# Value products one half-chunk later, with float16 weights and low parts in rings of four

## The diff under test

The value products of half-chunk i - 1 are issued in step i, those of the last half-chunk of a batch in the first step of the next. `phi` and `plo` get a fourth buffer, and ScalarE waits for the value products of four half-chunks back. VectorE normalises group 0 in the last step of a batch and group 1 in the first step of the next.

```diff
@@ -62,6 +62,7 @@
     QJ = 4
     ST = H // 2
     SR = 2 * N
+    RING = 4
 
     ctx = ExitStack()
     with ctx:
@@ -172,8 +173,8 @@
         qhi = [early(f"qhi{i}", [E + 1, 2, ROWS], F16) for i in range(2)]
         qlo = [early(f"qlo{i}", [E, 2, ROWS], F16) for i in range(2)]
         prob = [early(f"prob{i}", [KP, HW[0]]) for i in range(3)]
-        phi = [early(f"phi{i}", [KP, HW[0]], F16) for i in range(3)]
-        plo = [early(f"plo{i}", [KP, HW[0]], F16) for i in range(3)]
+        phi = [early(f"phi{i}", [KP, HW[0]], F16) for i in range(RING)]
+        plo = [early(f"plo{i}", [KP, HW[0]], F16) for i in range(RING)]
         mx = early("mx", [P, TILES, GROUPS])
         nmax = early("nmax", [P, TILES], F16)
         rden = early("rden", [P, HALF_TILES[0]])
@@ -701,11 +702,18 @@
                     rows = slice(a * P, (a + 1) * P)
                     o = ACC[g][:, a * P:a * P + E + 1]
 
-                    pe.matmul(o, phi[i % 3][:, rows], hi, start=(c == 0 and a == 0), stop=False, skip_group_check=True)
-                    pe.matmul(o[:, 0:E], phi[i % 3][:, rows], lo, start=False, stop=False, skip_group_check=True)
-                    ins = pe.matmul(o, plo[i % 3][:, rows], hi, start=False, stop=(c == KC - 1),
+                    pe.matmul(o, phi[i % RING][:, rows], hi, start=(c == 0 and a == 0), stop=False, skip_group_check=True)
+                    pe.matmul(o[:, 0:E], phi[i % RING][:, rows], lo, start=False, stop=False, skip_group_check=True)
+                    ins = pe.matmul(o, plo[i % RING][:, rows], hi, start=False, stop=(c == KC - 1),
                                     skip_group_check=True)
                 ins.then_inc(pv_done, 1)
+
+            def weigh_before(b, i):
+
+                if i > 0:
+                    weigh(b, i - 1)
+                elif b > 0:
+                    weigh(b - 1, CHUNKS - 1)
 
             def half(b):
 
@@ -725,11 +733,11 @@
                     n = 0 if last else MAXIMA[b % 2][i]
                     for m in range(n):
                         if m == 1:
-                            weigh(b, i)
+                            weigh_before(b, i)
                         maximum(b + 1, j)
                         j += 1
                     if n < 2:
-                        weigh(b, i)
+                        weigh_before(b, i)
                     prepare(i, "b")
                     if i in TURN[b % 2] and not last:
                         turn_maxima(b + 1, TURN[b % 2].index(i))
@@ -847,6 +855,7 @@
             prep("c0", 1)
             for b in range(B):
                 half(b)
+            weigh(B - 1, CHUNKS - 1)
 
 
             def done(ins):
@@ -1116,8 +1125,8 @@
 
                 wait_low(act, b, i - 3)
                 act.activation(prob[i % 3][:, 0:HW[g]], src, ACT.Exp).then_inc(prob_ready, 1)
-                wait(act, pv_done, CHUNKS * b + i - 2)
-                act.activation(phi[i % 3][:, 0:HW[g]], src, ACT.Exp).then_inc(phi_ready, 1)
+                wait(act, pv_done, CHUNKS * b + i - RING + 1)
+                act.activation(phi[i % RING][:, 0:HW[g]], src, ACT.Exp).then_inc(phi_ready, 1)
 
             def take_maxima(b, g):
                 act.wait_ge(mxT_full, 2 * b + g + 1)
@@ -1318,7 +1327,7 @@
 
                 _, g, _ = chunk(i)
                 dve.wait_ge(phi_ready, CHUNKS * b + i + 1)
-                dve.tensor_tensor(plo[i % 3][:, 0:HW[g]], prob[i % 3][:, 0:HW[g]], phi[i % 3][:, 0:HW[g]],
+                dve.tensor_tensor(plo[i % RING][:, 0:HW[g]], prob[i % 3][:, 0:HW[g]], phi[i % RING][:, 0:HW[g]],
                                   ALU.subtract).then_inc(plo_ready, 1)
 
             def normalise(b, g):
@@ -1342,8 +1351,10 @@
                         low_parts(b, i + 1)
                     elif not last:
                         low_parts(b + 1, 0)
-                    if i >= CHUNKS - 2:
-                        normalise(b, i - CHUNKS + 2)
+                    if i == CHUNKS - 1:
+                        normalise(b, 0)
+                    if i == 0 and b > 0:
+                        normalise(b - 1, 1)
                     for _ in range(0 if last else MAXIMA[b % 2][i]):
                         maximum(b + 1, j)
                         j += 1
@@ -1419,6 +1430,7 @@
             low_parts(0, 0)
             for b in range(B):
                 half(b)
+            normalise(B - 1, 1)
 
 
             n = [0]
```

## The program it belongs to

```python
q = (x @ Wq).reshape(b, lq, H, DK).transpose(0, 2, 1, 3)
kv = (y @ Wkv).reshape(b, lkv, 2, H, DK).transpose(2, 0, 3, 1, 4)
k, v = (kv[0], kv[1])
atten = jax.nn.softmax(jnp.einsum('bhid,bhjd->bhij', q, k) * SCALE, axis=-1)
res = jnp.einsum('bhij,bhjd->bhid', atten, v)
```

## Where the time went without the edit

| | us |
|---|---|
| median of three runs | 731.6 |
| the profiled execution, its own time | 733.55 |
| its span in the profile | 731.8 |
| TensorE matmul busy | 706.4 (97%) |
| VectorE busy | 599.3 (82%) |
| ScalarE busy | 527.1 (72%) |
| mean granted clock of TensorE | 0.995 |
| low parts `plo` on VectorE, 384 of 620 ns | 236.4 |
| maxima on VectorE, 336 of 669 ns | 216.8 |
| both exponentials on ScalarE, 768 of about 545 ns | 419.1 |

### Its profile

The page is one execution under the profiler, slowest core; times in us unless marked ns, Lnnn a source line. Parts: engine busy times, 40 slices in busy tenths (PEclk is TensorE's granted clock), DMA queues, the critical chain, the costliest instruction groups (busy, mean ns, idle before and its releaser), DMA issues.

```text
span 731.8 us, 19410 instructions
## 1 busy us (share of the span) xinstructions
PE 706.4 (97%) x7862; PEld 532.4 (73%) x7862; DVE 599.3 (82%) x1288; ACT 527.1 (72%) x1060; POOL 42.5 (6%) x78
## 2 busy tenths in 40 slices
PE   8889999999999999999999999999999999987897
PEld 5547877787778777777777777777777777555696
DVE  5679989998999899989998999899989885249933
ACT  3547888888888888888888888888788889114321
POOL 1000000000000000000000000000020000113200
PEclk9999999999999999999999999999999999999989
DMA  6200170000000000000000000000000000100001
GB/s 159 86 32 1 37 227 34 2 21 15 33 3 16 18 34 2 13 22 34 2 8 27 34 2 6 29 34 2 2 2 1 2 3 2 32 1 1 1 1 27
DMA packets 9164, 18.40 MB, mean 25 GB/s; under 512 B 1003, under 2 KB 4595, under 8 KB 9076
## 3 DMA queue, kind: packets, MB, share of 16 engines
q1 hardware_dynamic: 8148, 17.00, 7.4%
q10 hardware_dynamic: 928, 0.15, 0.2%
HBM read 16.24 MB, written 0.46 MB: 23 GB/s over the span
## 4 chain that ended last, share of the span: by engine, by line
PE 63%; DVE 28%; ACT 3%; issue 2%; DMA 2%; POOL 0%; SPq 0%; DVEq 0%
DVE mx L1307 13%; DVE plo L1321 8%; PE bank L685 8%; PE bank L686 7%; PE bank L687 7%; PE bank L704 5%; PE bank L706 5%; PE bank L705 5%; PE bank L663 5%; PE bank L882 3%; PE bank L612 2%; PE bank L636 2%; DMA cf<-in_ctx 2%; PE bank L627 2%; PE bank L671 1%
## 5 line engine op out<-in xcount | busy, mean ns | idle before, releaser
L1118 ACT ACTIVATE prob<-bank 125x512 f32<-125x512 f32 (+1 forms) x384 | 209.8, 546 | 77.5 <-PE bank L687 74.6
L1321 DVE TENSOR_TENSOR plo<-prob,phi 125x512 f16<-125x512 f32 (+1 forms) x384 | 236.4, 620 | 32.2 <-ACT phi L1120 28.2
L1307 DVE TENSOR_REDUCE mx<-bank 128x1 f32<-128x500 f32 x336 | 216.8, 669 | 2.4 <-PE bank L663 2.1
L1120 ACT ACTIVATE phi<-bank 125x512 f16<-125x512 f32 (+1 forms) x384 | 209.3, 545 | 0.0
L704 PE MATMUL bank<-cs,phi 125*128 125x97 f16 x1344 | 205.5, 207 | 0.9 <-DVE plo L1321 0.9
L706 PE MATMUL bank<-cs,plo 125*128 125x97 f16 x1344 | 204.6, 206 | 0.0
L705 PE MATMUL bank<-cs,phi 125*128 125x96 f16 x1344 | 204.1, 206 | 0.0
L705 PEld LDWEIGHTS bank<-cs,phi 125*128 125x128 f16 x1344 | 130.7, 97 | 30.6
L704 PEld LDWEIGHTS bank<-cs,phi 125*128 125x128 f16 x1344 | 130.0, 97 | 28.9 <-DVE plo L1321 11.6
L685 PE MATMUL bank<-qhi,cT 97*125 97x512 f16 (+1 forms) x384 | 140.4, 366 | 0.7 <-ACT qhi L1044 0.5
L686 PE MATMUL bank<-qlo,cT 96*125 96x512 f16 (+1 forms) x384 | 135.9, 354 | 0.0
(11 more groups left out here) (234 smaller groups left out, 869.9 us busy)
## 6 DMA issues: line engine op xcount, KB each, us to landing
cf<-in_ctx SPq DMA_DIRECT2D x16, 562.5 KB
fc<-in_L_ffn_fc2s SPq DMA_DIRECT2D x1, 2048.0 KB, 19.6
wkv<-in_L_xattn_Wkv SPq DMA_DIRECT2D x2, 384.0 KB, 11.1
wq<-in_L_xattn_Wq SPq DMA_DIRECT2D x1, 512.0 KB, 4.8
wproj<-in_L_xattn_Wproj SPq DMA_DIRECT2D x1, 512.0 KB, 15.8
x1p<-x SPq DMA_DIRECT2D x2, 224.0 KB
out<-res SPq DMA_DIRECT2D x2, 224.0 KB, 2.7
xin<-in_x SPq DMA_DIRECT2D x1, 224.0 KB
```

The lines of the kernel that those rows point to most:

```text
L1118: act.activation(prob[i % 3][:, 0:HW[g]], src, ACT.Exp).then_inc(prob_ready, 1)
L1120: act.activation(phi[i % 3][:, 0:HW[g]], src, ACT.Exp).then_inc(phi_ready, 1)
L1307: dve.tensor_reduce(mx[:, j // GROUPS, j % GROUPS:j % GROUPS + 1], mx_bank(b, j)[:, 0:GW], X, ALU.max).then_inc(mx_done, 1)
L1321: dve.tensor_tensor(plo[i % 3][:, 0:HW[g]], prob[i % 3][:, 0:HW[g]], phi[i % 3][:, 0:HW[g]], ALU.subtract).then_inc(plo_ready, 1)
```

## A guess before measuring

The prediction took VectorE to pace the kernel for most of the time, with TensorE following closely. It summed 731.6 + 4.8 (odd turns) - 2.5 (lifted waits) to about 733.9 us, between 727.5 and 738.5 us.

## Timing with the edit

Slower: a run takes 1.6% more time than it did.

The changed kernel takes 744.62 us (median of four runs, 741.93 to 744.83) against 731.73 us; the ratio is 1.0158, with a 95% interval of 1.0142 to 1.0174. It is slower, by 1.4 to 1.7%. The profiled execution took 744.56 us, with a span of 742.8 us, and the mean granted clock is 0.994 against 0.995: the clock has no part in it.

The account below looks back on a forecast made before the run.

Parts of the forecast that it names:

- slower as the likeliest side: Whole kernel: chances given as slower 0.42, faster 0.33, the same 0.25.
- Even batches ask later and pay nothing: Turns into even batches: TensorE asks for the normalised result later than in odd ones, so no loss there.
- The stall at the odd turn: Turns into odd batches: o0 waits some 0.8 us, ScalarE's scores come about 0.6 us late; 4.8 us in eight batches.
- The gain of 2.5 us: TensorE's waits for low parts, 10.1 us in 30 places between 110 and 660 us: about a quarter counted as gain.
- The reason given: Low parts come late only behind VectorE's queued maxima; VectorE stays busy, so a lifted wait returns as one for a maximum.
- The last batch ends with the same steps, within 0.3 us: End of the last batch: the same steps as before the change, the time differing by at most 0.3 us.
- The other side: TensorE runs ahead, feeds ScalarE earlier, queues absorb the odd-turn stall: 6 of 10.1 us return, 725.6 us; faster had 0.33.

## Afterwards

### Why the prediction missed

The prediction was 733.9 us, in a range of 727.5 to 738.5, with slower as the likeliest side. The side came out, the size didn't: 744.62 us, some 12.9 us of loss where 2.3 were forecast. That the side came out rests on the one stall that was foreseen; as told below, it made 3.5 us of the loss.

**The main cause.** With value products one half-chunk late, the last ones of a batch fall into the first step of the next, and both normalisations on VectorE have to follow them. They came to a place where TensorE and the maxima queue behind them, and left one where VectorE now stands idle, waiting for ScalarE's exponential (1.15 us at the turn into an even batch, 0.33 us into an odd one). An even batch became 0.94 us longer. With the normalisation of group 1 put into VectorE's wait for GpSimd, and nothing else changed, the kernel took 739.15 us (ratio 1.0077) instead of 744.62 (1.0158), and an even batch 37.29 us instead of 38.14. At the turn into an odd batch TensorE stood 0.72 us for the result of group 0; with the turns of the results put behind the value products the kernel took 740.66 us (ratio 1.0093), and an odd batch 36.92 us instead of 37.28. Both together gave 734.92 us (ratio 1.0034), so these two places make 1.24 of the 1.58%.

**"Even batches ask later and pay nothing"** is the step that failed, and it is the largest miss. It looked only at when TensorE asks for the normalised result, and there it was right: at the turns of the results TensorE waits 0.15 us in an even batch, where it waited 0.16 before. It didn't follow VectorE's own queue behind the moved instructions: a maximum, the statistics, a wait of 1.00 us for GpSimd, two low parts and then the maxima for which TensorE waits, 1.24 us at one matmul where it was 0.24. Six even batches at 0.94 us make 5.6 us, forecast as zero. The Trainium skill's page "DVE: scalar operands, raw-bit mode, write accounting and state across instructions", in the section on flops that outlive an instruction, calls VectorE's queue one in-order queue. By that rule, the trace agrees: in batch 4 the statistics start 0.58 us behind the start of the maximum ahead of them, at 203.84 against 203.26, and not earlier, though GpSimd's last write of their input had ended at 131.18.

**The stall at the odd turn** was forecast as 0.8 us of waiting, 0.6 of it lost, 4.8 us in eight batches. The wait was 0.72 us, and the mechanism is as it was told: the result of group 0 comes from behind the low parts of the next batch, and TensorE asks for it straight after the scores of half-chunk 2. The loss of an odd batch was 0.76 us in all and 0.82 in the last, 6.1 us together. Of this, 0.36 us each (0.95 in the last) came back when the turns were moved, 3.5 us in the eight odd batches. The term was missized in two ways: the stall itself was partly absorbed (0.72 us of waiting cost about 0.36), and a part was missing that comes later in the batch, 0.40 us by its end.

**The gain of 2.5 us** was a quarter of the 10.1 us that TensorE's weight loads waited for low parts between 110 and 660 us. It didn't come as a net gain: the waits went to 0.2 us, and with both turns mended the kernel was still 0.34% slower (0.23 to 0.45%) than before. The reason given was that low parts come late only where VectorE has a queue of maxima in front of them. That holds for 20 of the 30 waits, 7.1 us up to 600 us: from 178 to 190 us, around two of them, VectorE is busy for 12.00 of 12.00 us. The other ten, 3.0 us, lie in the last batch, which has no maxima. There VectorE is idle for 0.72 us in every two half-chunks, as these lines of the kernel before show:

```profile
607.27 1.37 DVE L1321 TENSOR_TENSOR plo<-prob,phi 125x512 f16<-125x512 f32 x2 [0.72 <-ACT phi L1120]
608.02 0.10 PEld L704 LDWEIGHTS bank<-cs,phi 125*128 125x128 f16 x1 [0.27 <-DVE plo L1321]
```

Lifting these waits won nothing either: two half-chunks of the last batch take 2.08 or 2.09 us before the change and after it. And a wait of the weight loads isn't idle time of TensorE in full: in the row of its matmuls, whose ends are modelled, only 0.5 us of waiting is put down to low parts in that stretch. With both turns mended, the weight loads have other waits between 110 and 660 us: at the maxima 9.0 us without a named releaser (8.2 before) and 3.8 us for the turned context (2.2 before), at the turn of the maxima 3.0 us (2.2 before), and 1.7 us for the low part of the query input that the self-attention made (`x1Tlo`, none before). That is 4.9 us come back under other names, and not only at the maxima, as was argued. Two batches are shorter than before: batch 14 by 0.10 us, and with its turn mended the last one by 0.13 us. Whether more of the gain is there and hidden by what the late value products cost isn't shown.

**"The last batch ends with the same steps, within 0.3 us"** was off too: from its first to its last exponential it took 25.86 us against 25.04, all of it from the stall at its turn (1.02 us of waiting there), since 24.91 us came out once the turns stood behind the value products.

**The other side**, that TensorE would run ahead and feed ScalarE earlier, is refuted: ScalarE's wait for scores grew from 74.6 to 81.0 us, and it was 76.2 us with both turns mended.

**What is left open.** With both turns mended, odd batches are 0.41 us and even ones 0.10 us longer than before, some 3.3 us in all. In the odd ones the delay comes in steps of about 0.13 us at half-chunks 6, 8 and 12, some of which are given back later. This part belongs to the late value products: from half-chunk 4 to its end an odd batch falls back by 0.34 to 0.36 us in the changed kernel, in that with both turns mended and in one whose late products catch up before the turn, with the normalisations in their old place (742.61 us). It falls back by nothing where only the normalisations were moved, and by nothing where only the rings were widened (ratio 0.9993, 0.9978 to 1.0008). Why the late products cost this is open. One reading fits: the value products between two scores now belong to the other group, and those of group 0 are four row blocks where group 1 has three, one block being three loads 0.04 us apart, 0.13 us. No run changed only that pairing, so this is argued and not shown. At the turns, the normalisations moved alone, with the value products in their old place, gave 739.88 us (1.0084): 0.63 of the 0.94 us of an even batch and 0.32 of the 0.76 us of an odd one. The other 0.31 us of an even batch come with the late products. Which wait brings them isn't shown: the one run that has late products and unmoved normalisations brought a stall of its own at the turn, 0.34 us of ScalarE.

### What to carry to other kernels

When one stage of a software pipeline is shifted by a step, list what depends on its last pass, and cost for each dependent not only its own wait but the queue behind it on its engine. Here 0.64 us of normalisation, moved by one step, made an even batch 0.63 us longer by itself and 0.94 us longer together with the late value products. A wait that is lifted is worth something only if nothing else holds the same work: 10.1 us of waits for VectorE gave no net gain, neither where VectorE was full nor in the last batch, where it was idle for 0.72 us of every 2.08. And a list of steps that is tuned by hand is tuned to the pipeline's depth: after a shift the neighbours' places (here one dictionary and one call) have to be moved along before the shift can be judged; here that took the loss from 1.58 to 0.34%.

The Trainium skill's page "Perfetto Trace Analysis", under its optimization strategies, advises to work on those engines that hold the matmul engine up on the critical path. This case agrees in its numbers, with the stress on the path: the 10.1 us were waits of TensorE's weight loads for VectorE, and lifting them brought no net gain, while 0.64 us of VectorE's work put before a maximum, with 0.18 us of waiting for the late value products, made it start 0.88 us later.

### What was not expected of the hardware

The kernel repeats itself to hundredths of a microsecond: across the six like batches of one execution the length differed by at most 0.02 us, and a kernel with wider rings gave the same lengths within 0.02. So the start of one recurring instruction, batch by batch, places a loss of 0.1 us in a run of 730 us, where the times of whole runs, 731.15 to 735.98 us for the kernel before in 19 runs, spread by more than the 0.3% that was to be seen.
